# Layer 0: SyncE issues the stores of x1 and of the upward maxima behind the four stores of the mean rows

### What does this kernel compute?

```python
def gn(v): ...                       # group norm, 16 groups, no affine part

def layer0(x):                       # x is gn(x)
    gate = sigmoid((max2x2(x) + mean2x2(x)) * mlp_w + 2 * mlp_b)
    fs = conv1x1(concat([x * gate, x]), conv_w) + conv_b
    maps = concat([max(fs, axis=1), mean(fs, axis=1)])      # over the 32 channels
    return sigmoid(conv7x7(maps, convout_w) + convout_b) * fs

def layer1(x):                       # x is gn(x)
    x1, x2 = cummax down, cummax up          # along the height
    x3, x4 = cummax right, cummax left       # along the width
    return conv1x1(concat([x, x1, x2, x3, x4]), W) + b

x = x + layer0(gn(x))
x = x + layer1(gn(x))
```

### What was edited?

In each step of layer 0, SyncE issued: window loads, then the stores of x1 and of the upward maxima, then the four stores of the mean rows. The last two have changed places. Each block keeps its own waits.

```diff
@@ -363,15 +363,6 @@
-                        if got := stage(img, j, u, SUMMED):
-                            at, t, n = got
-                            v = slot(u, SUMMED)
-                            sp.wait_ge(up_rows, ROWS * (n + 1))
-                            passed(sp, passed_sp)
-                            here = bass.ds(P * at, P), bass.ds(first_row(t), ROWS)
-                            sp.dma_start(x1_rows[here], fs[:, v, :].rearrange("p (r w) -> p r w", w=W)).then_inc(x1_stored[v], 16)
-                            sp.dma_start(up_dram[here], ups_rows[:, v % UPS]).then_inc(up_stored[v % UPS], 16)
-
                         if got := stage(img, j, u, MAPPED):
                             at, t, n = got
                             k = (u - MAPPED) % 2
@@ -381,6 +372,15 @@
                             for r in range(ROWS):
                                 sp.dma_start(maps[images, bass.ds(HALO + first_row(t) + r, 1), 1].rearrange("a r w -> (a r) w"),
                                              mean_rows[LANES * r:LANES * r + SET, k, :]).then_inc(maps_stored[k], 16)
+
+                        if got := stage(img, j, u, SUMMED):
+                            at, t, n = got
+                            v = slot(u, SUMMED)
+                            sp.wait_ge(up_rows, ROWS * (n + 1))
+                            passed(sp, passed_sp)
+                            here = bass.ds(P * at, P), bass.ds(first_row(t), ROWS)
+                            sp.dma_start(x1_rows[here], fs[:, v, :].rearrange("p (r w) -> p r w", w=W)).then_inc(x1_stored[v], 16)
+                            sp.dma_start(up_dram[here], ups_rows[:, v % UPS]).then_inc(up_stored[v % UPS], 16)
```

### Where does the old version spend its time?

One profiled execution on the slowest core, in us unless ns is written; L12 is line 12 of the kernel. 1 busy time (PEld: TensorE's weight loads), 2 busy tenths in 40 slices (PEclk: granted clock), 3 DMA queues, 4 the chain that ended last, 5 costly groups with the idle time before them and its releaser, 6 DMA issues. The chain is left out here.

```text
span 7733.2 us, 192549 instructions
## 1 busy us (share of the span) xinstructions
PE 5307.4 (69%) x72024; PEld 2141.7 (28%) x72024; DVE 6502.8 (84%) x6987; ACT 2744.8 (35%) x3334; POOL 2797.5 (36%) x2068
## 2 busy tenths in 40 slices
PE   0003676767666666676666666768888888888888
PEld 0001222222222222232222232223333333333333
DVE  9997777777777777777777777779999999999999
ACT  0001444444444444444444444422222222222222
POOL 0001545454555454454445454422222222222222
PEclk9999888788888877888778888889999999999999
DMA  9994666666666666666666666689888888988887
GB/s 414 425 428 185 220 228 220 230 218 229 220 226 221 214 222 210 224 225 219 225 216 222 225 220 219 209 307 331 309 308 309 307 311 284 310 312 306 311 306 229
DMA packets 557837, 2040.59 MB, mean 264 GB/s; under 512 B 159424, under 2 KB 159808, under 8 KB 426096
## 3 DMA queue, kind: packets, MB, share of 16 engines
q1 hardware_dynamic: 355952, 1485.51, 53.6%
q0 software_dynamic: 119296, 537.15, 20.5%
q10 hardware_dynamic: 81920, 8.45, 0.9%
HBM read 1208.47 MB, written 822.28 MB: 263 GB/s over the span
## 5 line engine op out<-in xcount | busy, mean ns | idle before, releaser
L607 PE MATMUL banks<-win,wa 32*32 32x512 f32 x32768 | 2519.7, 716 | 1318.1 <-DMA win<-maps 1254.8
L422 POOL TENSOR_TENSOR fs<-fs,xs 128x2048 f32<-128x2048 f32 x256 | 1161.0, 4535 | 1956.4 <-DVE ups_rows L555 1943.1
L607 PEld LDWEIGHTS banks<-win,wa 32*32 32x32 f32 x32768 | 947.5, 119 | 2108.7 <-issue 2060.0
L520 DVE SCALAR_TENSOR_TENSOR fs<-banks,fs 128x1024 f32<-128x1024 f32 x512 | 626.0, 1223 | 1000.2 <-ACT banks L432 982.9
L617 PE MATMUL banks<-xs,w_mix_now 32*32 32x512 f32 x8192 | 1393.8, 727 | 49.9 <-issue 30.0
L794 ACT ACTIVATE yt<-banks,st 128x512 f32<-128x512 f32 x1024 | 648.1, 684 | 1984.8 <-PE banks L832 1706.3
L770 POOL DMA_DIRECT2D out_y<-yt x1024 | 613.1, 605 | 2041.5 <-ACT yt L794 2001.3
L432 ACT ACTIVATE banks<-banks,vecs 128x1024 f32<-128x1024 f32 x512 | 557.1, 1088 | 2104.8 <-PE banks L607 1718.4
L617 PE MATMUL banks<-gated,w_mix_now 32*32 32x512 f32 x8192 | 1289.1, 682 | 6.2 <-issue 6.1
L555 DVE TENSOR_TENSOR ups_rows<-fs,ups_rows 128x512 f32<-128x512 f32 x1024 | 706.0, 689 | 31.2 <-POOL fs L422 4.9
L934 DVE TENSOR_TENSOR down<-xt,down 128x512 f32<-128x512 f32 x1024 | 703.4, 687 | 0.0
(11 more groups left out here) (85 smaller groups left out, 5644.1 us busy)
## 6 DMA issues: line engine op xcount, KB each, us to landing
xa<-in_x SPq DMA_DIRECT2D x128, 2048.0 KB, 23.4
xs<-in_x POOLq DMA_DIRECT2D x256, 1024.0 KB, 7.3
x<-fs SPq DMA_DIRECT2D x256, 1024.0 KB, 6.8
ups<-ups_rows SPq DMA_DIRECT2D x256, 1024.0 KB, 9.1
xt<-x SPq DMA_DIRECT2D x256, 1024.0 KB, 9.4
up<-ups SPq DMA_DIRECT2D x128, 2048.0 KB, 12.4
out_y<-yt POOLq DMA_DIRECT2D x1024, 256.0 KB, 9.3
win<-maps SPq DMA_DIRECT2D x2048, 64.0 KB
```

Source lines behind the costliest of these rows:

```text
L422: pool.tensor_tensor(fs[:, v, :], fs[:, v, :], xs[:, v, :], ALU.add).then_inc(x1s, 1)
L520: dve.scalar_tensor_tensor(rows, att_half[e], 1.0, rows, ALU.mult, ALU.mult, accum_out=x1_sums[:, e, bass.ds(n, 1)]).then_inc(products[e], 1)
L607: last = pe.matmul(banks[lanes(a), 4 + 2 * e + g, :], wa[lanes(r), h, e, :], win[lanes(r), (u - ATTEND) % 2, place, SHIFTS * h:SHIFTS * h ...
```

### How long did it take before?

| | before |
|---|---|
| median of 3 runs | 7680.87 us (7675.62 to 7686.04) |
| profiled execution, its own time | 7734.85 us |
| its span | 7733.2 us |
| busy over the span | VectorE 84%, TensorE 69%, GpSimd 36%, ScalarE 35% |
| from 1000 to 5000 us (inside layer 0) | VectorE 2962.72 us, TensorE 2718.12 us, DMA share 0.66, granted clock 0.81 |
| from 5150 to 7700 us (inside layer 1) | VectorE 2540.47 us, DMA share 0.87, granted clock 1.00 |

### What was predicted before the run?

A loop through SyncE's queue was taken to bound layer 0, with VectorE's 12.6 us a step as floor. Of 3.8 us possible, 2.5 over 256 steps gives 640 us: 7681 less 640 is about 7040 us, range 6800 to 7450.

### Faster or slower?

The kernel now needs 4.3% less time.

| | before | changed |
|---|---|---|
| median | 7678.24 us (7661.8 to 7686.04, 4 runs) | 7350.81 us (7320.74 to 7364.87, 4 runs) |
| ratio to before | | 0.9571, 95% interval 0.9537 to 0.9605 |
| span of the profiled execution | 7733.2 us | 7363.3 us |
| layer 0: its first to its last convolution matmul | 742.0 to 5062.1 us: 4320 us, 16.9 us a tile | 741.3 to 4691.6 us: 3950 us, 15.4 us a tile |
| layer 1: its first to its last matmul on x1 | 5101.1 to 7719.1 us: 2618 us | 4730.4 to 7349.1 us: 2619 us |

The kernel became 4.3% faster, 327 us of the median, which is 1.3 us for each of the 256 tiles. The two profiled executions lie 370 us apart, and all of that lies in layer 0, 1.45 us a tile; layer 1 takes the same time. Figures per tile from the traces stand on these two executions.

A forecast was written before the change was run, and what follows sets the result against it.

The forecast's parts named there:

- the loop through SyncE bounds layer 0: Layer 0, 17.0 us a step: VectorE waits for ScalarE, TensorE, the window load (5.0 us), then mean rows landing (3.9 us).
- layer 1 does not change: Stages other than layer 0: the prediction said they don't change.
- the large stores have slack: Layer 0, the two large stores in SyncE's queue: they can go later, since their buffers are wanted two steps later.
- the mean rows would land soon and little of SyncE's 3.9 us wait would stay: SyncE's queue: mean rows issue 2.7 us earlier and land some 2.5 us behind its end, during the large stores' issue.
- 1.3 of the 3.8 us possible would come back, leaving 2.5: Layer 0 step: gain bounded at 3.8 us, 2.5 expected; part of the drain moves to the window load's landing.
- The other side, the window landing late behind large stores: SyncE's queue: window's small reads, mixed with large stores, land later, say 1 us a step, ending at 7940 us; slower 0.11.

### Why was the prediction right in direction and too large in size?

**The main cause.** In the kernel before, the four small stores of the mean rows stood behind 2 MB of stores in SyncE's queue, and the window load has to wait for them to land. With the order changed SyncE's wait for them fell from 3.9 to 1.0 us a tile and the issue of one from 856 to 268 ns; the time went from 7678.24 to 7350.81 us. It was the bytes ahead: with four stores of 512 bytes put there instead, which cost SyncE about the same 2.3 us at that place, the kernel took 7295.96 us and lost nothing. With only x1 (1 MB) left ahead it took 7464.77 us. In these two kernels the issue of the mean rows ends equally late, about 4 us behind the window load's, so the slower issue alone doesn't explain the cost. How the effect divides between issue and landing was not measured further, and in SyncE's own time the gain shows as shorter issue: its waits together stayed at 4.1 us a tile.

The Trainium skill, "DMA: Bandwidth & Descriptors", section "Queues, rings and completion order", says that each DMA engine takes a queue's descriptors in ring order, and that a completion count lands only after every earlier write of that engine, across its queues. The rows agree with the first part (3.9 to 1.0 us when the large stores left the place ahead). The second would fit the maxima rows, which are in ScalarE's queue and still became SyncE's longest wait, 645.1 us; no run here isolates it.

**That the loop through SyncE bounds layer 0, and that layer 1 does not change:** right. Only the order of SyncE's issues was changed, and layer 0 fell from 4320 to 3950 us in the profiled executions. Layer 1 took 2618 and 2619 us.

**That the large stores have slack:** right. The one wait for their buffers in the changed kernel inside layer 0 is of 9.0 us.

**That the mean rows would land soon and little of SyncE's 3.9 us wait would stay:** this step failed. Their own wait fell to 1.0 us, but SyncE then waited 2.7 us a tile for the maxima rows, which ScalarE issues, and 4.1 us in all. The prediction looked only at the store that came last and did not ask which would come last next. Taking this wait away by the order alone brought nothing: with the maxima rows issued by SyncE ahead of the large stores its waits fell from 954 to 215 us in 3700 us, but issuing them took 2.2 to 3.6 us a tile, the window load started hardly sooner, and the kernel took 7384.33 us. Whether the wait for the maxima rows holds the step is open.

**That 1.3 of the 3.8 us possible would come back, leaving 2.5:** the way was right, the term mis-sized. The prediction took 2.5 us a tile, 640 us in all, and no row stood behind the 1.3 us that it left out. The gain was 1.45 us a tile in the profiled executions and 327 us by the medians, about half, so 2.3 to 2.4 us did not come. For the part left out the prediction named a cause, the window load standing right behind the 2 MB. With 1 MB of it taken away the kernel took 7060.2 us, 291 us less, and TensorE's wait for the window fell from 3.7 to 2.1 us a tile. That accounts for 1.3 us a tile for 1 MB. Place in the queue is not all of it: with the large stores moved to ScalarE's queue TensorE's wait for the window fell to 1.7 us a tile, but the loads of x landed later and the kernel took 7379.92 us. The rest up to VectorE's 12.6 us is open. So the range held, and the time came inside it with a wait that the prediction had not seen and a term sized at half of what it was.

**The other side, the window landing late behind large stores:** the run without 1 MB of the stores shows that they hold the window up, but TensorE's wait still fell from 5.0 to 3.7 us with the change; the effect took back part of the gain and not all.

A simple rule that each megabyte ahead costs a fixed time also fell. With one of the two megabytes gone, the order of before took 7415.06 us and the changed order 7060.2: 355 us apart, no less than with both.

### What carries over to other kernels?

Issue small stores that a later load waits for ahead of bulk stores that nobody wants soon; the price of the wrong order was as high here with 1 MB stored a tile as with 2. Before counting the whole wait as gain, look for the semaphore's other contributors and for what will stand directly ahead of the next load: here about three fifths of what VectorE's own work would have allowed was held back. An engine's waits can shrink (954 to 215 us) and the time stay, when its own issuing takes their place: add up issue and wait before reading a shorter wait as progress.

### What did the runs show of the hardware?

- Issue slows down behind bulk. A store of 8 KB took SyncE 856 ns (median) behind 2 MB in its queue, 420 ns behind 1 MB and 64 KB, and 268 ns with nothing large ahead in the same step.
- A second queue brought no more throughput. With the large stores in ScalarE's queue the window came sooner and the loads of x later (7.0 to 10.9 us to landing), at 7379.92 us in all and 242 GB/s inside layer 0, against 241 in the changed kernel. The Trainium skill, "DMA: Bandwidth & Descriptors", section "Rules for kernel authors", says that spreading transfers over the issuing engines does not help bandwidth, as they share the same 16 DMA engines; the run agrees.
- With shorter gaps TensorE also had a higher granted clock. Inside layer 0 it was 0.81 of the full 2.4 GHz before, 0.85 in the changed kernel and 0.88 with 1 MB of stores taken away. TensorE's busy time for the same matmuls fell from 11.6 us a tile (2718.12 us over 235 tiles) to 11.2 (2624.21 over 235). How much of the gain came through the clock was not separated. The changed kernel, then the one with the cut, in us, busy time of PE, PEld, DVE, ACT and POOL, granted clock, DMA share and GB/s:

```profile
1000.00:4700.00 3700.00, 2624.21 (x47594) 1130.14 (x47577) 2970.96 (x3313) 1930.13 (x2127) 2005.25 (x938) 0.85 0.73 241
```

```profile
740.00:4360.00 3620.00, 2797.54 (x51101) 1179.03 (x51109) 3173.38 (x3543) 2071.57 (x2279) 2141.84 (x1001) 0.88 0.62 194
```

In the timeline of TensorE before, the first matmuls behind a gap of 8.9 us take 1.10 us, and those behind one of 3.5 us take 0.66. These are two instances; behind another gap of 3.9 us (at 3045.09 us) they take 1.11.

```profile
3011.45 0.66 PE L607 MATMUL banks<-win,wa 32*32 32x512 f32 x8 [3.54 <-DMA win<-maps]
...
3029.86 1.10 PE L607 MATMUL banks<-win,wa 32*32 32x512 f32 x8 [8.90 <-DMA win<-maps]
```
